# A graph network's sheaf pass: parameters of a group ahead of its sums, sums and additions one group further back, window starts loaded eight at a time

## The chip, the cores and the metric

The kernel runs on one core of one Trainium2 chip. The metric is the device time of one execution in microseconds. The kernel before takes 10,899.2 us, the median of three runs (10,898.4 to 10,900.6). Times inside the kernel come from one profiled execution.

## The reference

Four graph layers follow one another over 12,500 nodes with 64 features and 212,500 edges sorted by target, each behind a layer norm and a ReLU and each added to its input: two mean aggregations (SAGE), a sheaf diffusion, a linear edge convolution and a GIN. Only the sheaf layer matters here. For every edge it computes:

```
hidden = relu([x_i, x_j] @ mlp1 + b1), and the same with i and j exchanged
6 parameters each = hidden @ mlp2 + b2       -> lower triangle of a 4 x 4 matrix, unit diagonal
F_ve, F_ue = orthogonal factor (QR) of the two 4 x 4 matrices
message (4 x 16) = F_ve^T F_ue x_j, scaled by the two degrees' roots
sum of the messages over the edges with the same target i; ELU; combined with x
```

## The kernel before, in words

Edges are worked in 208 groups of 1024, eight rows of 128 (`UT = 8`). The edges are sorted, so all targets of a group lie in a window of 128 nodes; its start is in `winI`. A loop body holds eight groups (`OCT`), here called a turn. Four engines and two DMA queues each run their own program over the groups and meet at semaphores; a program is written with a skew, so that in the visit of group e an engine also does later stages of earlier groups. `skewed_octets` sets the loops: the first eight visits unrolled, a loop of two turns, eight visits unrolled, then a loop of 22 turns. From the fourth turn on, pieces of node work (the layer's end for a chunk of 512 nodes) stand behind the visits: `front` on VectorE at the sixth to eighth visit (`take_lap`, `take_elu`, `norm_rows`), others on ScalarE, TensorE and SyncE. Groups alternate between two sets of buffers (`h = c % 2`) and four slots of gathered rows (`ring[c % 4]`). In the sheaf pass, in the visit of group e:

- GpSimd (L844 to L861) gathers the eight rows of 128 sources from HBM into a ring slot, once VectorE has finished the message of the group four back (`msg_ready`).
- SyncE (`hidden_inputs`) loads the group's relative targets (`relrow`) and the window's rows (`pqwin`).
- ScalarE (`step`, L1131): makes the transposed one-hot `oneT` of e from the spread targets, copies `qp` out of the gathered rows; then, for e-1, waits until the sums of e-3 are done (same `onehot` buffer), makes `nrel` and the one-hot with eight ACTIVATEs; then `hidden` of e, the one-hot's second half, `parameters` of e (copies of the 6 parameters from PSUM into `vecs` and `par`), and last the square roots of e-1 (`norms`).
- TensorE (`step`, L1507): spreads the targets of e over the partitions (`psC`); makes the parameters of e-1 in PSUM (`parP`), once VectorE has read the previous ones there (`par_read`); sums the messages of e-3 by its one-hot, 16 products in fp32, into `sums[0]` (tile `psA`); then the hidden inputs of e (`preT`).
- VectorE (`sheaf`, L1724): interleaves the vectors of e-1 (`vec`: the QR, from `q` = the PSUM copy and `p` = the SBUF copy `par` of the parameters) with the message of e-2 (`mes`: scaling, a product `prod`, four products with the gathered rows into `msg` and `rest4`). Near the end it calls `adding`: it loads the window's start of e-3 into a register and adds `sums[0]` into `acc` at that place. The last product into `rest4` signals `msg_ready`.

The order around the change is written out by hand; there is no planner. In the profile the helper `tt` (L1575) is the line of nearly all VectorE products, `mm` (L1211) that of TensorE's, and `copy` (L912) that of ScalarE's copies.

Of the kernel before, what the change touches and what calls it, by code (L numbers as in the profile page):

```python
# [6 lines left out]
I32 = mybir.dt.int32  # L7
# [4 lines left out]
P = 128  # L12
# [51 lines left out]
def gnn_kernel(nc, x, src, dst, edge_attr_16, W_l0, W_r0, b_l0, W_l1, W_r1, b_l1, W_out, b_out,  # L64
# [19 lines left out]
    with ctx:  # L84
# [41 lines left out]
        winI = sb("winI", [P, NG], I32)  # L126
# [390 lines left out]
        def _(sp):  # L517
# [189 lines left out]
            def sorted_():  # L707
# [12 lines left out]

                def hidden_inputs(e):

                    held(sp, sp_turns, (rel_spread, e.nth(1)))
                    rows_ = tab_rel[bass.ds(e.scaled(OCT * UT, e.c * UT), UT), :]
                    sp.dma_start(relrow, rows_.rearrange("(o t) p -> o (t p)", o=1)).then_inc(rel_in, 16)
                    start = sp.value_load(winI[0:1, bass.ds(e.index(), 1)], min_val=0, max_val=N - P)

                    held(sp, sp_turns, (preT_ready, e.nth(NCH - 1)))
                    sp.dma_start(pqwin[e.h][:, :], tab_parts[bass.ds(start, P), :]).then_inc(pq_in[e.h], 16)
# [96 lines left out]
                skewed_octets(sp, sheaf_inputs, lambda: None,  # L826
# [83 lines left out]
        def _(act):  # L910
# [193 lines left out]
            def sorted_():  # L1104
# [26 lines left out]
                def step(hid, vec):  # L1131
                    if hid:

                        n = hid.nth(NCH + 1)
                        act.wait_ge(rel_spread, hid.nth(2))
                        act.wait_ge(preT_ready, hid.nth(NCH))
                        ac.add(nc.scalar.activation(oneT, psC[:, :], ACT.Abs, bias=negp[:, :]))
                        ac.wait()
                        nc.scalar.activation(oneT, oneT, ACT.Relu, bias=1.0, scale=-1.0).then_inc(oneT_ready, 1)
                        held(act, act_turns, (landed[hid.r], hid.landed(SHEAF)))  # L1140
                        copy(qp[:, :, :], ring[hid.r][:, :, C:C + 2 * H]).then_inc(qp_ready, 1)
                    if vec:
                        h = vec.h
                        act.wait_ge(summed[h], vec.summed(SHEAF))
                        ac.add(nc.scalar.activation(nrel[h][:, :], rel[:, vec.cols()], ACT.Copy, scale=-1.0))
                        ac.wait()
                        for u in range(UT):
                            last = nc.scalar.activation(onehot[h][:, u, :], iotaB[:, :], ACT.Abs,  # L1148
                                                        bias=nrel[h][:, u:u + 1])
                        ac.add(last)  # L1150
                    if hid:
                        hidden(n)
                    if vec:
                        ac.wait()
# [16 lines left out]
                def back(s, j):  # L1171
                    if s == 1:
# [3 lines left out]
                skewed_octets(act, lambda e: step(e, e.before(1) if e.c else None),  # L1176
                              lambda: step(None, Group(0, NG - 1)), front, back,
# [31 lines left out]
        def _(pe):  # L1209
# [257 lines left out]
            def sorted_():  # L1467
# [39 lines left out]
                def step(hid, vec, add):  # L1507
                    if hid:
                        held(pe, pe_turns, (rel_in, hid.scaled(16 * OCT, 16 * (hid.c + 1))))
                        for t in range(2):  # L1510
                            last = mm(psC[:, t * 512:(t + 1) * 512], onesB[:, :], relrow[:, t * 512:(t + 1) * 512])
                        last.then_inc(rel_spread, 1)
                    if vec:
                        held(pe, pe_turns, (par_read, vec.nth(1 + NCH)))
                        parameters(vec.nth(NCH + 1))
                    if add:
                        held(pe, pe_turns, (msg_ready[add.h], add.pairs(3)))
                        held(pe, pe_turns, (added[1 - add.h], add.scaled(4, (add.c + 1) // 2 + 1 + NPAIR * SHEAF)))
                        held(pe, pe_turns, (onehot_ready[add.h], add.pairs(1 + NPAIR * SHEAF)), (added[add.h], add.summed(SHEAF)))
                        for n, lhs in enumerate((msg[add.h], rest4[add.h])):  # L1520
                            for u in range(UT):
                                last = mm(sums[0][0:C, :], lhs[:, u, :], onehot[add.h][:, u, :], start=(n + u == 0),
                                          stop=(n == 1 and u == UT - 1))
                        last.then_inc(summed[add.h], 1)
                    if hid:
# [12 lines left out]
                        last.then_inc(preT_ready, 1)  # L1538

                def trail():  # L1540
                    step(None, Group(0, NG - 1), Group(0, NG - 3))
                    step(None, None, Group(0, NG - 2))
                    step(None, None, Group(0, NG - 1))

                skewed_octets(pe, lambda e: step(e, e.before(1) if e.c else None, e.before(3) if e.c > 2 else None), trail,
# [24 lines left out]
        def _(dve):  # L1570
# [17 lines left out]
            v.memset(X[:, nfull:NB, :], 0.0).then_inc(padded, 1)  # L1588
            v.memset(narrow[C:C + 1, :], 0.0).then_inc(cleared, 1)
# [63 lines left out]
            def windows_start():  # L1653
# [3 lines left out]
                v.tensor_copy(winI[:, :], winF)  # L1657
# [66 lines left out]
            def sheaf(vec, mes, adding=None, tiles=UT, scratch=in_sbuf, raw=None, halves=None):  # L1724
# [66 lines left out]
                if vec:  # L1791
                    dve.wait_ge(dve_chain, vs)
                    ch.add(tt(coefs[:, :, 1], coefs[:, :, 0], spare_[:, :, 0], ALU.subtract))
                    vs = ch.value()
                if mes:
                    dve.wait_ge(dve_chain, ms)
                    product(0, total)
# [47 lines left out]
                if adding:  # L1845
                    adding()
# [309 lines left out]
            def sorted_():  # L2156
# [7 lines left out]
                def window_start(e):  # L2164
                    return dve.value_load(winI[0:1, bass.ds(e.index(), 1)], min_val=0, max_val=N - P)  # L2165
# [71 lines left out]

                def step(vec, mes, add_):
                    def adding():
                        add(SHEAF, add_, window_start(add_))  # L2240
# [3 lines left out]
                    if mes:  # L2244
# [3 lines left out]
                          adding if add_ and mes else None, scratch=in_psum, raw=parP,  # L2248
                          halves=(msg[mes.h], rest4[mes.h]) if mes else None)

                def trail():
                    step(Group(0, NG - 1), Group(0, NG - 2), Group(0, NG - 3))
                    step(None, Group(0, NG - 1), Group(0, NG - 2))
                    step(None, None, Group(0, NG - 1))

                skewed_octets(dve, lambda e: step(*(e.before(n) if e.c >= n else None for n in (1, 2, 3))), trail,
# [48 lines left out]
```

## Time and profile before

| | |
|---|---|
| profiled execution | 10,899.9 us, span 10,898.1 us |
| VectorE busy over the span | 4546.7 us (42%) |
| GpSimd busy | 7772.3 us (71%) |
| TensorE busy | 6063.0 us (56%) |
| ScalarE busy | 2102.0 us (19%) |
| DMA | 424.95 MB, mean 39 GB/s |

The shares are averages over five edge passes with different limits. The page's slices of 272 us show VectorE at one to four tenths except in slices 17 to 25, the sheaf pass, where it is at eight. There TensorE stands at seven tenths, ScalarE at six, GpSimd at six to seven, and the granted TensorE clock at eight tenths of full speed. A stretch is read from its own waits: "idle before, released by" says what ended an engine's idle time, and "issue" means that no other engine's event in the profile ended it.

### The profile page before, as it was taken

What the parts mean: (1) busy time and instruction counts of PE and PEld (TensorE: products, weight loads), DVE (VectorE), ACT (ScalarE), POOL (GpSimd) and SP (SyncE); (2) the same over time, 40 slices, a digit from 0 to 9 for tenths busy, and PEclk for the clock granted to TensorE, in tenths of its full rate; (3) what the DMA queues carried; (4) which work ended last, traced back from release to release, by engine and by line L of the source; (5) the groups of instructions that cost most, each with busy time, mean ns of one, the idle gap of its engine ahead of it and who ended that gap; (6) DMA issues with size and microseconds to landing.
All of it is one profiled execution on the core that took longest, in us unless ns stands there. A gap on an engine that the chain in (4) does not pass through costs nothing.

```text
span 10898.1 us, 169011 instructions
## 1 busy us (share of the span) xinstructions
PE 6063.0 (56%) x33212; PEld 5077.9 (47%) x33212; DVE 4546.7 (42%) x11039; ACT 2102.0 (19%) x5704; POOL 7772.3 (71%) x8227
## 2 busy tenths in 40 slices
PE   3555555535555555877777775344444455555556
PEld 2444444434444544666666664333333333333334
DVE  4444444413333333888888885122222222222222
ACT  1000000000000001666666663000000001111111
POOL 4777777677777775766666665777777767777775
PEclk8666666656666665888888886555655556656655
DMA  4111111122222221211111111111111111111111
GB/s 53 30 32 30 31 31 31 29 53 59 60 59 60 59 60 42 43 41 41 41 41 41 41 41 29 29 29 29 29 30 29 29 30 34 35 34 34 34 35 38
DMA packets 600927, 424.95 MB, mean 39 GB/s; under 512 B 425325, under 2 KB 468401, under 8 KB 600193
## 3 DMA queue, kind: packets, MB, share of 16 engines
q0 software_dynamic: 262912, 350.68, 15.2%
q1 hardware_dynamic: 324273, 64.68, 3.1%
q14 instruction: 698, 5.72, 0.2%
q10 hardware_dynamic: 13008, 3.28, 0.2%
q8 instruction: 36, 0.59, 0.0%
HBM read 386.43 MB, written 31.54 MB: 38 GB/s over the span
## 4 chain that ended last, share of the span: by engine, by line
POOL 51%; issue 24%; DVE 10%; PE 9%; ACT 3%; DVEq 1%; DMA 1%; POOLq 0%; SPq 0%; ACTq 0%
POOL ringS L861 26%; POOL srcI L861 12%; POOL dstI L861 12%; PE psA L1211 7%; ACT onehot L1148 2%; PE psD L1211 1%; DVE prod L1575 1%; PE psB L1211 1%; DVEq L2165 1%; DVE psB L1575 1%; DVE onehot L1575 1%; DVE work L1575 1%; DVE vecs L1575 1%; DVE vecA L1575 1%; DVE psB L1753 1%
## 5 line engine op out<-in xcount | busy, mean ns | idle before, releaser
L861 POOL DMA_INDIRECT ringS<-tab_h,ixS x3328 | 3143.1, 944 | 1254.6 <-issue 1033.1
L1575 DVE TENSOR_TENSOR acc<-acc,psA 64x128 f32 (+2 forms) x1040 | 293.8, 282 | 4136.2 <-PE psA L1211 4020.5
L1211 PE MATMUL psA<-onehot,msg 128*64 128x128 f32 x6656 | 1425.2, 404 | 1056.0 <-DVE onehot L1575 733.9
L1211 PE MATMUL psA<-onehot,ringS 128*65 128x128 f32 (+2 forms) x4992 | 1114.0, 415 | 1586.8 <-DVE onehot L1575 858.3
L861 POOL DMA_INDIRECT srcI<-tab_h,ixS x1664 | 1571.7, 945 | 507.4 <-issue 506.8
L1211 PEld LDWEIGHTS psA<-onehot,msg 128*64 128x64 f32 x6656 | 1285.3, 216 | 1312.6 <-issue 1310.7
L861 POOL DMA_INDIRECT dstI<-tab_h,ixS x1560 | 1473.4, 944 | 475.7 <-issue 475.4
L1211 PEld LDWEIGHTS psA<-onehot,ringS 128*65 128x65 f32 (+2 forms) x4992 | 1023.0, 257 | 1655.1 <-issue 1655.0
L1575 DVE TENSOR_TENSOR onehot<-psD,rel 128x1024 f32<-128x1024 f32 x832 | 1015.2, 1220 | 249.9 <-issue 249.9
L861 POOL DMA_INDIRECT ringS<-tab_sheaf,ixS x832 | 791.7, 952 | 459.0 <-issue 238.8
L1211 PE MATMUL psA<-onehot,srcI 128*65 128x128 f32 (+2 forms) x2496 | 559.2, 417 | 766.1 <-DVE onehot L1575 538.7
L1211 PE MATMUL psA<-onehot,dstI 128*65 128x128 f32 (+2 forms) x2340 | 527.8, 417 | 757.7 <-DVE onehot L1575 469.5
L1211 PEld LDWEIGHTS psA<-onehot,srcI 128*65 128x65 f32 (+2 forms) x2496 | 513.3, 259 | 804.2 <-issue 804.2
L1211 PEld LDWEIGHTS psA<-onehot,dstI 128*65 128x65 f32 (+2 forms) x2340 | 478.6, 256 | 797.4 <-issue 797.4
L912 ACT ACTIVATE stH<-hT 64x512 f32 (+3 forms) x75 | 47.2, 629 | 3362.9 <-DVE acc L1575 3362.9
L861 POOL DMA_INDIRECT srcI<-tab_sheaf,ixS x416 | 394.5, 948 | 233.1 <-issue 140.8
L1575 DVE TENSOR_TENSOR work<-psD,shared 128x1024 bf16<-128x1024 f32 x416 | 489.9, 1219 | 118.1 <-issue 118.1
L1148 ACT ACTIVATE onehot<-iotaB,nrel 128x128 f32<-128x128 bf16 x1664 | 508.6, 388 | 6.8
L861 POOL DMA_INDIRECT dstI<-tab_sheaf,ixS x416 | 396.1, 952 | 129.1 <-issue 125.3
L1211 PE MATMUL psA<-onehot,rest 128*64 128x128 f32 x3328 | 479.8, 307 | 0.0
L1211 PEld LDWEIGHTS psA<-onehot,rest 128*64 128x64 f32 x3328 | 467.9, 164 | 0.0
L1211 PE MATMUL psC<-webd,hreT 128*128 128x512 f32 x416 | 319.7, 860 | 95.2 <-ACT hreT L912 95.2
(253 smaller groups left out, 8252.3 us busy)
## 6 DMA issues: line engine op xcount, KB each, us to landing
side<-tab_h SPq DMA_DIRECT2D x9984, 0.2 KB
ringS<-tab_h,ixS POOLq DMA_INDIRECT x3328
side<-tab_h SPq DMA_DIRECT2D x3328, 0.5 KB
srcI<-tab_h,ixS POOLq DMA_INDIRECT x1664
dstI<-tab_h,ixS POOLq DMA_INDIRECT x1560
ringS<-tab_sheaf,ixS POOLq DMA_INDIRECT x832
attr<-in_edge_attr SPq DMA_DIRECT2D x207, 64.0 KB
srcI<-tab_sheaf,ixS POOLq DMA_INDIRECT x416
```

What stands on the lines that cost most here:

```text
L861: pool.indirect_dma_start(slot, None, table[:, :], bass.IndirectOffsetOnAxis(ap=index, axis=0))\
L912: return nc.scalar.activation(out_, in_, ACT.Copy)
L1148: last = nc.scalar.activation(onehot[h][:, u, :], iotaB[:, :], ACT.Abs, bias=nrel[h][:, u:u + 1])
L1211: return nc.tensor.matmul(out_, lhsT, rhs, start=start, stop=stop)
L1575: return v.tensor_tensor(out_, a, b, op)
L1753: ch.add(v.reciprocal(inverse, sc[2][:, 0:S, :]))
L2165: return dve.value_load(winI[0:1, bass.ds(e.index(), 1)], min_val=0, max_val=N - P)
```

## The change

TensorE's visit of e now begins with the hidden inputs of e, then spreads the targets of e+1 (a first spread stands ahead of the pass), makes the parameters of e in the same visit, and sums e-3. The parameters wait until ScalarE has copied the ones before (`par_copied`) instead of until VectorE has read them (`par_read`). ScalarE makes the one-hot of e-2 instead of e-1, the square roots stay with e-1. VectorE adds the sums of e-4 instead of e-3, ahead of the first message product instead of behind the squares, and reads all parameters from the SBUF copy (`raw=None`). The window starts of eight groups are loaded into registers at the turn's first visit; `winI` has four empty places in front for the skew. SyncE loads one more row of targets at the end.

VectorE, one step of the first turn, before: the end of a step, `vecA` are the squares, `rest40` the last message product.

```order
L1575 TENSOR_TENSOR msg0<-psA,msg0 128x512 [waits dve_chain]
L1575 TENSOR_TENSOR vecs1<-vecB,psB 128x16x8 [waits dve_chain]
L1575 TENSOR_TENSOR vecA<-vecs1 128x256 [waits dve_chain]
L2165 TENSOR_LOAD winI
L2165 ISA x2
L1575 ISA [waits summed1,added0,added1]
L1575 TENSOR_TENSOR acc<-acc,psA 64x128
L1719 TENSOR_REDUCE sc3<-vecA 128x64 [waits dve_chain]
L1575 TENSOR_TENSOR rest40<-psB,ringS0 128x512 [waits dve_chain]
```

The addition stands between the squares and their reduction, with a load of the register ahead of it. VectorE now, the same kind of step in the last visits; the first message product is `msg0<-psB,srcI`.

```order
L1728 TENSOR_REDUCE psB<-prod 128x128 [waits dve_chain]
L1583 TENSOR_TENSOR psB<-psB,diag 128x16 [waits dve_chain]
L1583 ISA [waits summed0,added1,added0]
L1583 TENSOR_TENSOR acc<-acc,psA 64x128
L1583 TENSOR_TENSOR msg0<-psB,srcI 128x512 [waits dve_chain]
L1583 TENSOR_TENSOR vecs1<-psB,par1 128x16 [waits dve_chain]
L1583 TENSOR_TENSOR psA<-psB,srcI 128x512
```

The addition stands ahead of the first message product, and no load is with it. The load stands at the start of a turn, here behind the branch into the first loop:

```order
L415 UNCONDITIONAL_BRANCH
L415 ISA
L2250 TENSOR_LOAD winI
L2250 ISA x16
L2260 ISA
L1754 REGISTER_ALU [waits landed2]
L1583 TENSOR_TENSOR psB<-par1 128x16x2 [waits par_copied]
```

One load and sixteen register instructions come before the turn's first product. TensorE in the loop, before, around the inputs of a group of odd number (`pqwin1`); `w2bd` and `narrow` mark the parameters, `onehot` the sums.

```order
L1211 MATMUL psD<-shared,pqwin1 32x128 x12
L1211 MATMUL psD<-ident,qp 128x128
L365 REGISTER_ALU
L1211 MATMUL psC<-shared,onesB 128x512 [waits rel_in]
L1211 MATMUL psC<-shared,onesB 128x512
L1211 MATMUL psD<-narrow,ones 128x96 [waits par_read,hid_ready]
L1211 MATMUL psD<-w2bd,hreT 128x48 x2
L365 REGISTER_ALU [waits msg_ready1]
L1211 MATMUL psA<-onehot1,msg1 64x128 [waits added0,onehot_ready1,added1]
L1211 MATMUL psA<-onehot1,msg1 64x128 x7
L1211 MATMUL psA<-onehot1,rest41 64x128 x8
```

The same place now:

```order
L1218 MATMUL psD<-shared,pqwin1 32x128 x12
L1218 MATMUL psD<-ident,qp 128x128
L366 REGISTER_ALU
L1218 MATMUL psC<-shared,onesB 128x512 [waits rel_in]
L1218 MATMUL psC<-shared,onesB 128x512
L1218 MATMUL psD<-narrow,ones 128x96 [waits par_copied,hid_ready]
L1218 MATMUL psD<-w2bd,hreT 128x48 x2
L366 REGISTER_ALU
L1218 MATMUL psA<-onehot0,msg0 64x128 [waits msg_ready0,added1,onehot_ready0,added0]
L1218 MATMUL psA<-onehot0,msg0 64x128 x7
L1218 MATMUL psA<-onehot0,rest40 64x128 x8
```

The cyclic order of inputs, spread, parameters and sums is the same; the sums behind an odd group's parameters are those of the other buffer set, one group further back, and the parameters wait for another semaphore.

The diff, cut to its core:

```diff
...
+        SKEW = 4
+        winI = sb("winI", [P, NG + OCT], I32)
...
+                def relative(e, first):
+                    held(sp, sp_turns, (rel_spread, e.nth(1)))
+                    rows_ = tab_rel[bass.ds(first, UT), :]
+                    sp.dma_start(relrow, rows_.rearrange("(o t) p -> o (t p)", o=1)).then_inc(rel_in, 16)
+
                 def hidden_inputs(e):
-
-                    held(sp, sp_turns, (rel_spread, e.nth(1)))
-                    rows_ = tab_rel[bass.ds(e.scaled(OCT * UT, e.c * UT), UT), :]
-                    sp.dma_start(relrow, rows_.rearrange("(o t) p -> o (t p)", o=1)).then_inc(rel_in, 16)
-                    start = sp.value_load(winI[0:1, bass.ds(e.index(), 1)], min_val=0, max_val=N - P)
+                    relative(e, e.scaled(OCT * UT, e.c * UT))
+                    start = sp.value_load(winI[0:1, bass.ds(e.nth(SKEW), 1)], min_val=0, max_val=N - P)
...
-                def step(hid, vec):
+                def step(hid, vec, row):
...
-                    if vec:
-                        h = vec.h
-                        act.wait_ge(summed[h], vec.summed(SHEAF))
-                        ac.add(nc.scalar.activation(nrel[h][:, :], rel[:, vec.cols()], ACT.Copy, scale=-1.0))
+                    if row:
+                        h = row.h
+                        act.wait_ge(summed[h], row.summed(SHEAF))
+                        ac.add(nc.scalar.activation(nrel[h][:, :], rel[:, row.cols()], ACT.Copy, scale=-1.0))
...
+                def trail():
+                    step(None, Group(0, NG - 1), Group(0, NG - 2))
+                    step(None, None, Group(0, NG - 1))
+
+                skewed_octets(act, lambda e: step(e, e.before(1) if e.c else None, e.before(2) if e.c > 1 else None),
+                              trail, front, back,
...
-                def step(hid, vec, add):
-                    if hid:
-                        held(pe, pe_turns, (rel_in, hid.scaled(16 * OCT, 16 * (hid.c + 1))))
-                        for t in range(2):
-                            last = mm(psC[:, t * 512:(t + 1) * 512], onesB[:, :], relrow[:, t * 512:(t + 1) * 512])
-                        last.then_inc(rel_spread, 1)
-                    if vec:
-                        held(pe, pe_turns, (par_read, vec.nth(1 + NCH)))
-                        parameters(vec.nth(NCH + 1))
-                    if add:
-                        held(pe, pe_turns, (msg_ready[add.h], add.pairs(3)))
-                        held(pe, pe_turns, (added[1 - add.h], add.scaled(4, (add.c + 1) // 2 + 1 + NPAIR * SHEAF)))
-                        held(pe, pe_turns, (onehot_ready[add.h], add.pairs(1 + NPAIR * SHEAF)), (added[add.h], add.summed(SHEAF)))
-                        for n, lhs in enumerate((msg[add.h], rest4[add.h])):
-                            for u in range(UT):
-                                last = mm(sums[0][0:C, :], lhs[:, u, :], onehot[add.h][:, u, :], start=(n + u == 0),
-                                          stop=(n == 1 and u == UT - 1))
-                        last.then_inc(summed[add.h], 1)
+                def spread_rel(e):
+                    held(pe, pe_turns, (rel_in, e.scaled(16 * OCT, 16 * (e.c + 1))))
+                    for t in range(2):
+                        last = mm(psC[:, t * 512:(t + 1) * 512], onesB[:, :], relrow[:, t * 512:(t + 1) * 512])
+                    last.then_inc(rel_spread, 1)
+
+                def step(hid, add):
...
+                        spread_rel(hid.before(-1))
+                        held(pe, pe_turns, (par_copied, hid.nth(NCH)))
+                        parameters(hid.nth(NCH + 1))
+                    if add:
...
+                    for n in (3, 2, 1):
+                        step(None, Group(0, NG - n))
+
+                spread_rel(Group(0, 0))
...
-                v.tensor_copy(winI[:, :], winF)
+                v.tensor_copy(winI[:, SKEW:SKEW + NG], winF)
...
                     vs = ch.value()
+                if adding:
+                    adding()
                 if mes:
                     dve.wait_ge(dve_chain, ms)
...
                     vs = ch.value()
-                if adding:
-                    adding()
                 if vec:
                     dve.wait_ge(dve_chain, vs)
...
+                begins = []
+
+                def window_starts(e):
+                    _, begins[:] = nc.values_load_multi_w_load_instructions(winI[0:1, bass.ds(e.nth(0), OCT)],
+                                                                            engines=[dve.engine], min_val=0, max_val=N - P)
+
                 def step(vec, mes, add_):
                     def adding():
-                        add(SHEAF, add_, window_start(add_))
+                        add(SHEAF, add_, begins[(add_.c + SKEW) % OCT])
 
                     if add_ and not mes:
                         adding()
...
                         dve.wait_ge(landed[mes.r], mes.landed(SHEAF))
                     sheaf((vec.nth(NCH + 1), vec.h) if vec else None,
                           (mes.nth(NCH + 1), mes.h, ring[mes.r], msg[mes.h][:, :, :], msg_ready[mes.h]) if mes else None,
-                          adding if add_ and mes else None, scratch=in_psum, raw=parP,
+                          adding if add_ and mes else None, scratch=in_psum, raw=None,
                           halves=(msg[mes.h], rest4[mes.h]) if mes else None)
 
+                def visit(e):
+                    if e.s == 0:
+                        window_starts(e)
+                    step(*(e.before(n) if e.c >= n else None for n in (1, 2, 4)))
+
                 def trail():
-                    step(Group(0, NG - 1), Group(0, NG - 2), Group(0, NG - 3))
-                    step(None, Group(0, NG - 1), Group(0, NG - 2))
+                    window_starts(Group(0, NG))
+                    step(Group(0, NG - 1), Group(0, NG - 2), Group(0, NG - 4))
+                    step(None, Group(0, NG - 1), Group(0, NG - 3))
+                    step(None, None, Group(0, NG - 2))
                     step(None, None, Group(0, NG - 1))
 
-                skewed_octets(dve, lambda e: step(*(e.before(n) if e.c >= n else None for n in (1, 2, 3))), trail,
+                skewed_octets(dve, visit, trail,
...
```

## Rows read from the trace of the kernel before

**Rows 1.** Two stretches: us, busy us (instructions) by engine, PEclk, DMA, GB/s.
```profile
4356.00:4635.00 279.00, 221.02 (x1811) 186.24 (x1812) 245.31 (x811) 192.64 (x571) 207.22 (x218) 0.82 0.21 43
4700.00:6500.00 1800.00, 1352.22 (x10974) 1146.87 (x10972) 1542.40 (x5070) 1211.38 (x3461) 1209.70 (x1272) 0.80 0.20 41
```

**Rows 2.** VectorE's waits, 4700 to 6500 us: total, times, longest.
```profile
DVE acc L1575 <- issue: 89.9, 159, 0.7
DVE psB L1575 <- ACT par L912: 61.1, 55, 2.2
```

**Rows 3.** TensorE's waits in the same stretch.
```profile
PE psA L1211 <- DVE rest L1575: 255.9, 114, 4.5
```

**Rows 4.** VectorE in time, a step's end: start us, us, engine, line.
```profile
5796.35 0.42 DVE L1575 TENSOR_TENSOR vecA<-vecs 128x256 f32<-128x256 f32 x1
5797.36 0.28 DVE L1575 TENSOR_TENSOR acc<-acc,psA 64x128 f32 x1 [0.59 <-issue]
5797.56 0.40 DVE L1719 TENSOR_REDUCE sc<-vecA 128x64 f32<-128x256 f32 x1
```

**Rows 5.** SyncE around a load of 32 values, next pass.
```profile
6921.83 0.23 SPq L757 DMA_DIRECT2D side<-tab_h  x1
...
6924.39 0.68 SPq L757 DMA_DIRECT2D side<-tab_h  x2
```

**Rows 6.** TensorE's sums of two groups; their stretches with granted clock.
```profile
5789.11 3.57 PE L1211 MATMUL psA<-onehot,msg 128*64 128x128 f32 x16 [1.01 <-DVE rest L1575]
5792.52 1.91 PE L1211 MATMUL psA<-onehot,rest 128*64 128x128 f32 x16
...
5869.17 1.96 PE L1211 MATMUL psA<-onehot,msg 128*64 128x128 f32 x16
...
5789.10:5792.50 3.40, 3.39 (x16) 0.50 0.21 44
5869.20:5872.90 3.70, 3.68 (x33) 1.00 0.22 47
```

**Rows 7.** ScalarE in order of time, behind the second of these sums.
```profile
5872.50 0.40 ACT L912 ACTIVATE qp<-srcI 128x256 f32<-128x256 f32 x1
...
5877.50 0.30 ACT L912 ACTIVATE par<-psD 128x96 f32<-128x96 f32 x1
```

**Rows 8.** GpSimd's gathers at three places.
```profile
5795.77 0.94 POOL L861 DMA_INDIRECT ringS<-tab_sheaf,ixS  x1 [0.30 <-issue]
...
5831.60 0.94 POOL L861 DMA_INDIRECT ringS<-tab_sheaf,ixS  x1 [1.74 <-DVE rest L1575]
...
5878.16 0.94 POOL L861 DMA_INDIRECT dstI<-tab_sheaf,ixS  x1 [0.30 <-issue]
5879.41 0.94 POOL L861 DMA_INDIRECT dstI<-tab_sheaf,ixS  x1 [0.30 <-issue]
```

**Rows 9.** VectorE: four step starts (reciprocals), an end, a message product.
```profile
5758.73 0.56 DVE L1753 RECIPROCAL psB<-sc 128x64 f32<-128x64 f32 x1
...
5821.30 0.54 DVE L1753 RECIPROCAL psB<-sc 128x64 f32<-128x64 f32 x1
...
5830.10 0.67 DVE L1575 TENSOR_TENSOR rest<-psB,ringS 128x512 f32<-128x512 f32 x1
...
5870.16 0.55 DVE L1753 RECIPROCAL psB<-sc 128x64 f32<-128x64 f32 x1
...
5879.75 0.55 DVE L1753 RECIPROCAL psB<-sc 128x64 f32<-128x64 f32 x1
...
5882.54 0.69 DVE L1575 TENSOR_TENSOR msg<-psB,ringS 128x512 f32<-128x512 f32 x1
```

**Rows 10.** ScalarE, a copy that waited for gathered rows.
```profile
5881.98 0.42 ACT L912 ACTIVATE qp<-dstI 128x256 f32<-128x256 f32 x1 [0.56 <-DMA dstI<-tab_sheaf,ixS]
```

**Rows 11.** One product from PSUM (count, busy, mean ns) and from SBUF.
```profile
L1575 DVE TENSOR_TENSOR diag<-psD,vecs 128x16 f32<-128x16 f32 x159 | 27.9, 175 | 0.0
...
4328.00 0.18 DVE L1575 TENSOR_TENSOR diag<-par,vecs 128x8 f32<-128x8 f32 x1
```

More of the change, by code:

```diff
@@ L125, in gnn_kernel @@
                  for h in range(2)]
-        winI = sb("winI", [P, NG], I32)
+        SKEW = 4
+        winI = sb("winI", [P, NG + OCT], I32)
         acc = sb("acc", [P, NPAD])
@@ L824, in sheaf_inputs @@
                         refill(SHEAF, e)
-                skewed_octets(sp, sheaf_inputs, lambda: None,
+                skewed_octets(sp, sheaf_inputs, lambda: relative(Group(0, NG), 0),
                               lambda s, j: load_xr(j, B) if s == 5 else None,
@@ L1152, in step @@
                         hidden(n)
-                    if vec:
+                    if row:
                         ac.wait()
@@ L1175, in sorted_ @@
                 act.wait_ge(stored, stores(B, SHEAF, NCH))
-                skewed_octets(act, lambda e: step(e, e.before(1) if e.c else None),
-                              lambda: step(None, Group(0, NG - 1)), front, back,
+                def trail():
[3 more added lines that the diff above has]
+                              trail, front, back,
                               lambda u, part: ac.enter(u, 3 * OCT), ac.leave)
@@ L1505, in sorted_ @@
                 pe.wait_ge(node["loop_T_copied"], at("loop_T_copied", 2, NCH - 1))
-                def step(hid, vec, add):
-                    if hid:
-                        held(pe, pe_turns, (rel_in, hid.scaled(16 * OCT, 16 * (hid.c + 1))))
-                        for t in range(2):
-                            last = mm(psC[:, t * 512:(t + 1) * 512], onesB[:, :], relrow[:, t * 512:(t + 1) * 512])
-                        last.then_inc(rel_spread, 1)
-                    if vec:
-                        held(pe, pe_turns, (par_read, vec.nth(1 + NCH)))
-                        parameters(vec.nth(NCH + 1))
-                    if add:
-                        held(pe, pe_turns, (msg_ready[add.h], add.pairs(3)))
-                        held(pe, pe_turns, (added[1 - add.h], add.scaled(4, (add.c + 1) // 2 + 1 + NPAIR * SHEAF)))
-                        held(pe, pe_turns, (onehot_ready[add.h], add.pairs(1 + NPAIR * SHEAF)), (added[add.h], add.summed(SHEAF)))
-                        for n, lhs in enumerate((msg[add.h], rest4[add.h])):
-                            for u in range(UT):
-                                last = mm(sums[0][0:C, :], lhs[:, u, :], onehot[add.h][:, u, :], start=(n + u == 0),
-                                          stop=(n == 1 and u == UT - 1))
-                        last.then_inc(summed[add.h], 1)
+                def spread_rel(e):
[4 more added lines that the diff above has]
+                def step(hid, add):
                     if hid:
@@ L1538, in step @@
                         last.then_inc(preT_ready, 1)
+                        spread_rel(hid.before(-1))
+                        held(pe, pe_turns, (par_copied, hid.nth(NCH)))
+                        parameters(hid.nth(NCH + 1))
+                    if add:
+                        held(pe, pe_turns, (msg_ready[add.h], add.pairs(3)))
+                        held(pe, pe_turns, (added[1 - add.h], add.scaled(4, (add.c + 1) // 2 + 1 + NPAIR * SHEAF)))
+                        held(pe, pe_turns, (onehot_ready[add.h], add.pairs(1 + NPAIR * SHEAF)), (added[add.h], add.summed(SHEAF)))
+                        for n, lhs in enumerate((msg[add.h], rest4[add.h])):
+                            for u in range(UT):
+                                last = mm(sums[0][0:C, :], lhs[:, u, :], onehot[add.h][:, u, :], start=(n + u == 0),
+                                          stop=(n == 1 and u == UT - 1))
+                        last.then_inc(summed[add.h], 1)
                 def trail():
[L1541 to L1545, printed above, removed]
+                    for n in (3, 2, 1):
+                        step(None, Group(0, NG - n))
+                spread_rel(Group(0, 0))
+                skewed_octets(pe, lambda e: step(e, e.before(3) if e.c > 2 else None), trail,
                               lambda s, j: mix3(j, B) if s == 4 else None,
@@ L1588, in _ @@
             v.memset(X[:, nfull:NB, :], 0.0).then_inc(padded, 1)
+            v.memset(winI[:, :], 0)
             v.memset(narrow[C:C + 1, :], 0.0).then_inc(cleared, 1)
@@ L2164, in window_start @@
                 def window_start(e):
-                    return dve.value_load(winI[0:1, bass.ds(e.index(), 1)], min_val=0, max_val=N - P)
+                    return dve.value_load(winI[0:1, bass.ds(e.nth(SKEW), 1)], min_val=0, max_val=N - P)
                 def one_hot(k, e):
```

## The prediction

> **What bounds the kernel now.** I read the page's slices first: they place the sheaf pass, the only stage that the change edits, at about 4356 to 6680 us, with VectorE at eight tenths. The table by stretch comes next [rows 1]: in 1800 us of its steady part VectorE is busy 1542.4 us, GpSimd 1209.7, ScalarE 1211.4, and TensorE's granted clock averages 0.80. So VectorE is nearest to a bound, yet idle for 258 us. VectorE's waits say where [rows 2]: 89.9 us in 159 places before the `acc` addition, with no other engine named ("issue") and 61.1 us at a step's first product, ended by ScalarE's copy of the parameters. (A gap behind the branch of the loop over eight groups is the largest other part; the change leaves it.) 159 additions are 159 groups, so a group costs 11.32 us and a turn of the loop 90.6 us. TensorE's waits complete it [rows 3]: 255.9 us in 114 places, sums that wait for VectorE's last product `rest`. This closes a ring: `rest`, the sums, ScalarE's one-hot (it waits until the sums have left its buffer), the hidden activation queued behind that, TensorE's parameters, ScalarE's copies, VectorE's next step. The 61.1 us are what this ring is longer than VectorE's own step.
>
> **The load of the window start.** Rows 4 show a step's end: the squares `vecA` start at 5796.35, the addition follows 0.59 us of nothing at 5797.36, the reduction `sc` at 5797.56. From `vecA` to `sc` are 1.21 us. The addition's own 0.20 is moved, not removed, and without the load `sc` would follow `vecA` after its 0.42: 1.21 - 0.20 - 0.42 = 0.59 us at most. The addition's three waits remain in a new place, behind a reduction that can hide their decoding; if it does not, the saving falls to 0.3. I take 0.5, so 4.0 us per turn. One load of eight values takes its place per turn. Nearest rows [rows 5]: SyncE's load of 32 values leaves 2.33 us between two of its transfers (end 6922.06, next 6924.39), against 0.59 for one value on VectorE. Interpolated, 0.59 + 7 x (2.33 - 0.59)/31 = 1.0 us; the bounds are 0.6 and 2.3. It stands at the turn's start, behind the branch, where nothing hides it.
>
> **The waits.** TensorE's cyclic order hardly changes: inputs, spread, parameters, sums. But the sums behind the parameters of group e are now for e-3 instead of e-2: VectorE finished their message one whole step earlier, and their one-hot is as old. So they no longer wait for `rest`. The trace has such a case [rows 6]: sums that start at 5869.17 without idle time, sixteen message instructions in 1.96 us, all done by 5872.9, 3.7 us at a granted clock of 1.00 (2.4 GHz). Ordinarily they follow 1.01 us of waiting at 5789.11, take 3.57 us for the same sixteen at 0.50 (1.2 GHz), and end at 5794.43, 5.3 us. With the sums early, ScalarE goes from its copy of `qp` at 5872.50 to the end of `par` at 5877.80 [rows 7], 5.3 us, without a wait for the sums. Then the 61.1 us go: 61.1/159 x 8 = 3.1 us per turn. What is late next is the gather.
>
> **GpSimd.** A gather instruction starts every 1.25 us (5878.16, 5879.41 [rows 8]), eight to a group: 10.0 us. A group's slot is free when the message of four groups back is done, 0.83 us behind VectorE's `rest` (end 5830.77 [rows 9], start 5831.60 [rows 8]). From there to VectorE's first use: 0.83, then 9.7 for eight gathers, 1.6 to land (last end 5880.35 [rows 8], `qp` at 5881.98 [rows 10]), 5.3 on ScalarE: 17.4 us. VectorE covers this with two steps. A plain step without waits is 9.59 us (5870.16 to 5879.75 [rows 9]), 9.1 after the change. Two are 18.2, so a single gather is in time by 0.7 us, but each further one loses 10.0 - 9.1 = 0.9. Of a turn's five plain steps the first three run free, the fourth waits 0.4, the fifth 0.9; the three steps that also carry node work are longer than 10 us and let GpSimd catch up. I charge 1.3 us per turn, with 0 and 4.5 (all five) as ends.
>
> **The early addition.** It moves from the end of VectorE's step to its first third, ahead of the message product that overwrites the buffer which the sums read; that product starts 2.8 us behind the step's reciprocal (5879.75, 5882.54 [rows 9]). Queued behind it are the rest of the step, and with that GpSimd's slot and ScalarE's square roots. In a step that starts on time the sums end well before it. In a step that waited for its parameters, they start 1.0 us ahead of the reciprocal (5869.17 [rows 6], 5870.16 [rows 9]) and end 2.7 us behind it if they take 3.7, 4.3 if they take 5.3: a stall of 0 to 1.5. For the two late steps per turn I charge 1.0 together, with ends 0 and 3.0.
>
> **SBUF copies.** Four instructions a group read `par` in SBUF instead of PSUM. The trace has one of them in both forms [rows 11]: 175 ns from PSUM over 16 elements, 0.18 us from SBUF over 8 in the node stage. I take nothing; with 0.05 us per group to either side the ends are 10 us in all. The Trainium skill (VectorE: DVE Perf Modes, The TRN2 errata) gives VectorE a fixed 58 cycles for an SBUF source and 120 for a PSUM source; 62 cycles at 0.96 GHz over four instructions and 208 groups would be 54 us less, an estimate from that page. The rows show no such gap. The new wait for `par_copied` ahead of the parameters is for a copy one group back, and hides behind the wait for the hidden activation. ScalarE's and SyncE's work stays the same; one more spread, one more step at the end and a memset at the start cost about 2 us together.
>
> **Sum.** Per turn: -4.0 + 1.0 - 3.1 + 1.3 + 1.0 = -3.8 us. Node work starts behind the first 27 groups, so 181 groups or 22.6 turns get this: -86 us. The first 27 groups take 279 us [rows 1], 10.33 each; GpSimd at 10.0 leaves at most 0.3 of it, 9 us, of which I take 4. With +2 at the ends: -88 us. The profiled execution took 10,899.9 us (span 10,898.1 and 1.8 around it), which gives 10,812 us; the median of the runs, 10,899.2, lies 0.7 lower.
>
> **Rivals.**
> - *VectorE alone decides.* The four slots absorb GpSimd's lag and the addition never stalls: -4.0 + 1.0 - 3.1 = -6.1 per turn, -138 and -4: 10,758 us. For it: in the long steps GpSimd idles and has room. Against: 17.4 of 18.2 us leave it little.
> - *The gathers keep most of it.* All five plain steps go at GpSimd's 10.0: -4.0 + 1.0 - 3.1 + 4.5 = -1.6 per turn, -36; with the load at 2.3, -0.3 and -7: 10,864 to 10,893 us. For it: a `qp` that waits for gathered rows is there already [rows 10]. Against: the long steps reset the lag each turn. That TensorE isn't what delays the parameters, so that the change leaves the 61.1 us where they are, comes out at the same place: -4.0 + 1.0 + 1.3 = -1.7, 10,861 us.
> - *Slower: VectorE's reads hold GpSimd.* The four instructions, some 0.19 us each, now have two SBUF inputs. If a gather instruction stood still under each, GpSimd would need 10.0 + 0.76 = 10.8 us a group. Ahead of the two long steps a turn's six steps take 10.43 us each (5758.73 to 5821.30 [rows 9]) and would take 10.8: +2.2. The long ones lose their loads, -1.0, the turn gains one, +1.0: +2.2 per turn, +50, and (10.8 - 10.33) x 27 = +13: 10,963 us. It decides from 10.43 us per gathered group on, a hold of 0.1 us for each of the four. Against: the gather from 5795.77 [rows 8] takes its usual 0.94 though `vecA`, with both inputs in SBUF, starts under it at 5796.35 [rows 4]. The Trainium skill (SBUF — State Buffer, Who interferes with whom) states that a VectorE instruction with two SBUF inputs contends with a GpSimd instruction that reads SBUF. By that rule this rival could hold; the one overlap in the rows shows no delay.
>
> **How the numbers follow.** Forecast 0.55 (own range 10,780 to 10,850, from the ends of load, gather and addition); VectorE alone 0.15; the gathers keep most 0.20; GpSimd held 0.07; something else that is slower 0.03. About 0.2%, 22 us, is what a measurement of this kernel can tell from no change. Faster than that, below 10,877, are the forecast, the first rival and a little over half of the second: 0.82. Within it lies the rest of the second: 0.09. Slower: 0.09 (the last two, rounded). The range of 8 in 10 goes from the first rival to the middle of the second, 10,755 to 10,880.
>
> **What would show it.** Right: no idle time by "issue" before `acc` in the pass; sums directly behind the parameter products, near 3.7 us; VectorE's wait for `par` a third of what it was or less, and what is left of it preceded by a `qp` that waits for gathered rows; a gap at each turn's start some 1 us longer; turns near 86.8 us. Wrong: an addition that waits a microsecond per step for the sums; gathers longer than 0.95 us; plain steps still near 9.6 us, which would refute the load; turns that keep their 90 us while both waits are gone, which would give the bound to GpSimd.

## The result, and the profile after

The changed kernel takes 10,934.9 us (median of 7 runs, 10,924.5 to 10,946.0) against 10,898.4 for the kernel before (7 runs): a ratio of 1.0033, interval 1.0021 to 1.0044. It is 36 us slower where 88 us less were forecast. Its profiled span is 10,933.0 us, 34.9 more than before.

The starts of a VectorE instruction that occurs once per step give the length of a turn. In the timeline of the kernel before, two reciprocals lie 21 turns apart:

```profile
4735.67 0.54 DVE L1753 RECIPROCAL psB<-sc 128x64 f32<-128x64 f32 x1
...
6635.97 0.54 DVE L1753 RECIPROCAL psB<-sc 128x64 f32<-128x64 f32 x1
```

The same two in the changed kernel:

```profile
4737.19 0.55 DVE L1762 RECIPROCAL psB<-sc 128x64 f32<-128x64 f32 x1
...
6670.29 0.55 DVE L1762 RECIPROCAL psB<-sc 128x64 f32<-128x64 f32 x1
```

1900.30 and 1933.10 us are 90.5 and 92.1 us per turn. 32.8 of the 34.9 us arise there, turn by turn, and 1.5 were there before the first of these rows. So what has to be explained is why a turn didn't fall to the 86.8 us that were forecast.

The stretch of [rows 1], after (same columns):

```profile
4700.00:6500.00 1800.00, 1409.09 (x10832) 1174.72 (x10832) 1517.35 (x4981) 1199.79 (x3412) 1191.64 (x1255) 0.77 0.17 40
```

VectorE is busy 25 us less than in [rows 1] and does 89 instructions less in the same time: it waits more. Its waits after, to compare with [rows 2]:

```profile
DVE psB L1583 <- issue: 107.6, 19, 5.9
DVE acc L1583 <- PE psA L1218: 57.4, 57, 2.0
DVE psB L1583 <- ACT par L915: 56.5, 20, 2.9
```

And the one wait of the kernel before that answers to the first of these, the gap behind the loop's branch:

```profile
DVE psB L1575 <- issue: 54.8, 20, 2.9
```

The wait by "issue" before `acc` (89.9 us) is gone, as forecast. Three things eat it up. The gap at a turn's start grew from 2.74 us (54.8/20) to 5.66 (107.6/19). The wait for `par` hardly shrank, from 61.1 to 56.5 us, though it is now one wait of 2.8 us per turn instead of 55 small ones. And the addition now waits for TensorE's sums, 57.4 us. The stretch holds 159 additions before and 156 after, so per turn of eight: -4.5 (loads), +2.9 (gap), -0.2 (`par`), +2.9 (sums): +1.1 of the +1.6. Of the rest, +0.3 each come from VectorE's wait for ScalarE's exponentials in the node work and from the reads of `par` in SBUF (both below 0.1 us per step).

**The gap.** The view of a single source line shows what the sequencer of VectorE does there (operation, count, ns min/median/max). The load's line after:

```profile
L2250 DVEq FUSED_REGOPS  x152: 183/183/196, 4763.9 to 6424.5; - x152
L2250 DVEq SEQ_ASSERT  x152: 23/23/29, 4764.1 to 6424.7; - x152
L2250 DVEq TENSOR_LOAD <-winI x19: 600/609/617, 4763.3 to 6421.9; - x19
```

The load itself takes 0.61 us for eight values. Behind it stand, for each value, a register operation of 183 ns and an assertion of 23 ns: the check that the start lies in its range. 0.61 + 8 x 0.206 = 2.26 us, and with the pauses between these instructions 2.9. These are the sixteen ISA instructions that the order of the changed kernel lists behind the load. The kernel before shows their price on its own line (of the two register operations per load there, the shorter stands ahead of the load and the longer, up to 190 ns, is the check's):

```profile
L2165 DVEq FUSED_REGOPS  x318: 57/127/190, 4710.7 to 6499.9; - x159
L2165 DVEq SEQ_ASSERT  x159: 23/23/23, 4700.0 to 6490.4; - x159
L2165 DVEq TENSOR_LOAD <-winI x159: 300/305/317, 4710.8 to 6499.5; - x159
```

**The one wait for par.** It stands at the same place of every turn. The timeline there, all engines (start us, us, engine, line; in brackets the idle time and what ended it):

```profile
5427.14 3.68 PE L1218 MATMUL psA<-onehot,msg 128*64 128x128 f32 x16
...
5430.61 2.50 PE L1218 MATMUL psA<-onehot,rest 128*64 128x128 f32 x16
...
5433.05 0.63 PE L1227 MATMUL psB<-ident,dstI 128*64 128x128 f32 x4
5433.25 0.28 DVE L1583 TENSOR_TENSOR acc<-acc,psA 64x128 f32 x1 [0.79 <-PE psA L1218]
...
5433.87 0.59 ACT L915 ACTIVATE hT<-psB 64x512 f32 x1 [4.68 <-PE psB L1227]
...
5437.18 0.38 PE L1218 MATMUL psD<-shared,pqwin 128*32 128x128 bf16 x12 [3.51 <-ACT qp L915]
...
5442.30 0.30 DVE L1583 TENSOR_TENSOR psB<-par 128x32 f32<-128x32 f32 x2 [2.86 <-ACT par L915]
```

ScalarE's copy `hT` belongs to the node work. It waits 4.68 us for four transposes of TensorE (`psB<-ident,dstI`, from `turn_h3` behind the visit `s == 1`), and these stand behind the sums. Queued behind `hT` on ScalarE are the transposed one-hot and `qp` of the next group, so TensorE idles 3.51 us for its inputs and VectorE 2.86 us for `par`. In the kernel before, the same three instructions:

```profile
5413.52 0.60 PE L1220 MATMUL psB<-ident,dstI 128*64 128x128 f32 x4
...
5416.76 3.42 PE L1211 MATMUL psA<-onehot,msg 128*64 128x128 f32 x16 [0.29 <-issue]
...
5417.14 0.60 ACT L912 ACTIVATE hT<-psB 64x512 f32 x1
```

There the transposes precede the sums and `hT` doesn't wait. The change moved parameters and sums to the end of TensorE's visit; the node pieces stay behind the visit, and so have come to stand behind the sums.

### The profile page after: what moved, and what is told of

The parts are those of the page before. It is cut to its first block, busy times and chain, and to the rows that moved or that the text cites. A ratio compares the mean times of both kernels' runs of the same rounds, so it can differ in the third digit from the quotient of the medians.

```text
span 10933.0 us, 168310 instructions
## 1 busy us (share of the span) xinstructions
PE 6148.0 (56%) x33214; PEld 5128.8 (47%) x33214; DVE 4547.2 (42%) x11040; ACT 2110.9 (19%) x5704; POOL 7775.4 (71%) x8227
## 4 chain that ended last, share of the span: by engine, by line
POOL 41%; issue 22%; PE 18%; DVE 12%; ACT 3%; DVEq 2%; DMA 1%; POOLq 0%; SPq 0%; ACTq 0%
POOL ringS L864 21%; PE psA L1218 12%; POOL srcI L864 10%; POOL dstI L864 10%; PE psD L1218 3%; DVE work L1583 3%; DVE onehot L1583 3%; PE psB L1218 2%; ACT onehot L1151 1%; DVEq L2174 1%; PE psC L1218 1%; DVE vecA L1583 1%; DVEq L2250 1%; DVE psB L1583 1%; DVE vecs L1583 0%
## 5 line engine op out<-in xcount | busy, mean ns | idle before, releaser
L1218 PE MATMUL psA<-onehot,msg 128*64 128x128 f32 x6656 | 1389.7, 396 | 812.7 <-DVE onehot L1583 752.6
L1218 PEld LDWEIGHTS psA<-onehot,msg 128*64 128x64 f32 x6656 | 1246.7, 211 | 1066.2 <-issue 1053.0
```

What stands on the lines that cost most here:

```text
L1218: return nc.tensor.matmul(out_, lhsT, rhs, start=start, stop=stop)
```

## The experiments

The table gives for each kernel the ratio to the kernel before, run on the same chip, and the mean length of 20 turns, between two reciprocals of its timeline that lie 20 turns apart. The chip of the last four ran the kernel before in 10,916.6 us, that of the first four in 10,898.3, so I compare ratios across them and not microseconds; no other kernel ran on both. A turn's length comes from one profiled execution and moves by 0.1 to 0.2 us with the turn that one starts from; the profiled executions of "no range check" and "seven gathers" lie 9 and 13 us below the medians of their kernels.

| kernel | time, us | ratio | turn, us |
|---|---|---|---|
| before | 10,898.3 | 1 | 90.5 |
| changed | 10,934.9 | 1.0033 | 92.2 |
| changed, transposes ahead | 10,897.0 | 1.0000 (0.9991 to 1.0009) | 90.0 |
| changed, no range check | 10,866.1 | 0.9973 (0.9963 to 0.9982) | 88.9 |
| before, load of eight | 10,895.2 | 0.9997 (0.9988 to 1.0006) | 90.3 |
| before, transposes behind | 11,004.3 | 1.0099 (1.0083 to 1.0114) | 95.2 |
| changed, ahead and no check | 10,849.6 | 0.9940 (0.9927 to 0.9954) | 87.7 |
| before, load of eight, no check | 10,866.3 | 0.9955 (0.9941 to 0.9968) | 88.7 |
| changed, ahead, seven gathers | 10,834.7 | 0.9926 (0.9912 to 0.9939) | 87.6 |
| changed, single loads early | 10,907.5 | 0.9991 (0.9982 to 1.0000) | 90.3 |

**The transposes ahead of the sums.**

```diff
                         parameters(hid.nth(NCH + 1))
+                    if between:
+                        between()
                     if add:
...
+                    step(e, e.before(3) if e.c > 2 else None,
+                         (lambda: turn_h3(e.u, B)) if e.s == 1 and e.c >= OCT * (LEAD + 1) else None)
...
```

> The changed kernel, with the four node transposes of the second visit put back ahead of TensorE's sums. Theory A: they are what ScalarE's copy hT waits 4.7 us for, and the late inputs behind it make both the wait for par at the fourth visit (2.85 us a turn) and the waits of the addition for the sums (2.98 us a turn). Both go: a turn of 92.1 us falls to about 86.4, some 125 us in all, 10,810 us. Theory B, the gathers hold the parameters back: the wait moves to qp on gathered rows, turns stay near 90 us or above, 10,890 to 10,935. Theory C, the early place of the addition makes its own stalls: only the wait for par goes, turns of 89.3 us, 10,872.

Theory B by the time and by the turns (10,897 us, 90.0 us per turn). Of theory A only half holds: the wait for `par` goes, 7.4 us in place of 56.5. But the addition waits longer for the sums, 72.8 us, and ScalarE's copies of `qp` now wait for gathered rows 187 us in 100 places, five per turn, where the changed kernel shows 65 us:

```profile
DVE acc L1589 <- PE psA L1218: 72.8, 62, 2.6
...
DVE psB L1589 <- ACT par L915: 7.4, 7, 1.6
```

```profile
ACT qp L915 <- DMA srcI<-tab_sheaf,ixS: 75.0, 40, 4.0
ACT qp L915 <- DMA ringS<-tab_sheaf,ixS: 71.8, 40, 2.8
...
ACT qp L915 <- DMA dstI<-tab_sheaf,ixS: 40.6, 20, 2.6
```

Taking the node work's delay away uncovered the gathers.

**No range check.** The option that leaves out the check of the loaded values is set; the sixteen instructions are gone, the load stays.

```diff
...
-                                                                            engines=[dve.engine], min_val=0, max_val=N - P)
+                                                                            engines=[dve.engine], min_val=0, max_val=N - P,
+                                                                            skip_runtime_bounds_check_because="setup clamps the starts to 0..N - P")
...
```

> The changed kernel; the range check of the eight loaded window starts is left out, so the load stands without its 16 register instructions. Theory A, those instructions are most of the 2.9 us by which the gap at a turn's start grew: the gap falls from 5.66 to about 3.4 us, 2.3 us in each of 26 turns, 60 us in all, 10,875 us. Theory B, the price is the load's own latency (or fetching behind the branch): gap and time stay, 10,935.

Theory A: 68.8 us less than the changed kernel. VectorE's waits in the same stretch show the gap at 70.0/20 = 3.5 us, so the load alone costs 0.8:

```profile
DVE psB L1583 <- issue: 70.0, 20, 3.7
```

**The load of eight in the kernel before.** `winI` gets its empty places in front and the load at the turn's first visit, as in the change; order, waits and the place of the addition stay as before.

```diff
-                        add(SHEAF, add_, window_start(add_))
+                        add(SHEAF, add_, begins[(add_.c + SKEW) % OCT])
```

> The kernel before, with the load of eight window starts per turn in place of one per visit, and nothing else of the change. Theory A, the load costs 2.9 us a turn and the single loads were worth 0.5 each, but not in the two steps that then wait for par: -3.2 + 2.9, about -0.3 a turn, 10,880 to 10,900 us, near 10,892. Theory as predicted, 1.0 us for the load and 4.0 saved: -3.0 a turn, 10,831.

Theory A; the predicted price is refuted. The waits before the additions are gone (3.8 us are left of 89.9), the gap is 113.5/20 = 5.7 us, and the wait for `par` has grown from 61.1 to 94.6 us:

```profile
DVE psB L1576 <- issue: 113.5, 20, 5.9
DVE psB L1576 <- ACT par L913: 94.6, 70, 3.1
```

**The transposes behind the sums in the kernel before.** `turn_h3` is called in the next visit, behind parameters and sums.

> The kernel before, with the four node transposes put behind the parameters and sums that follow them, the place that they have in the changed kernel. Theory A, this place alone delays ScalarE: hT waits 3 to 5 us a turn, VectorE's wait for par grows by 2 to 3 us a turn, 10,940 to 10,965 us. Theory B, the place is of no account without the other edits: 10,898.

Theory A, more strongly than expected: 106 us. `hT` waits 5.4 us per turn, and VectorE's wait for `par` is 145.7 us. The waits of the two engines:

```profile
DVE psB L1581 <- ACT par L912: 145.7, 57, 5.9
...
ACT hT L912 <- PE psB L1220: 97.0, 18, 5.7
```

**Both mended: transposes ahead, no range check.** The two edits above together.

> The changed kernel with both edits: the transposes ahead of the sums, and no range check of the eight loaded starts. Theory A, with the transposes ahead the gathers set the pace in the plain steps, and the gap at a turn's start is time in which GpSimd catches up: the gains do not add, turns of 88 to 88.9 us, 10,840 to 10,866 us, near 10,855. Theory B, they are independent: 38 + 69 us less than the changed kernel, 10,828, turns of 87.9 or less.

Theory B, by the ratio and the turn. The chip was another: 0.9940 x 10,898.3 is 10,833 us, and the turn, 87.7 us, is 1.2 shorter than without the transposes' move and 2.3 shorter than with the check. (The interval of the ratio, 10,819 to 10,848 us, takes in the lower end of theory A's range; its turns of 88 to 88.9 us don't come.) So GpSimd takes little or nothing of the gain back. Late gathers are still there, though. The timeline at a plain step:

```profile
5161.94 0.42 ACT L915 ACTIVATE qp<-ringS 128x256 f32<-128x256 f32 x1 [2.00 <-DMA ringS<-tab_sheaf,ixS]
...
5162.68 0.38 PE L1218 MATMUL psD<-shared,pqwin 128*32 128x128 bf16 x12 [1.56 <-ACT qp L915]
...
5166.62 3.23 PE L1218 MATMUL psA<-onehot,msg 128*64 128x128 f32 x16
...
5169.69 1.91 PE L1218 MATMUL psA<-onehot,rest 128*64 128x128 f32 x16
...
5171.83 0.28 DVE L1589 TENSOR_TENSOR acc<-acc,psA 64x128 f32 x1 [1.31 <-PE psA L1218]
```

`qp` waits for rows, the inputs wait for `qp`, the sums start late and end late, and the addition waits. Here a late gather shows in VectorE's waits under the name of the sums. Over the stretch these are 3.7 us per turn:

```profile
DVE acc L1589 <- PE psA L1218: 76.2, 70, 2.1
```

**The kernel before with the load of eight and no check.**

> The kernel before with the load of eight starts per turn and without its range check, nothing else of the change. Theory A, the check is 2.2 us of the turn's gap here too: from the 10,895 us of the same kernel with the check to about 10,845 (turns of 88.1 us), so that moving sums and additions back was worth less than nothing. Theory B, the ring over rest and the sums holds these turns at 90.3 and the gap was cover: 10,885 to 10,895.

Theory A by the ratio (0.9955 x 10,898.3 = 10,849 us), but not its conclusion: beside the mended change, which has the same load without the check, its turn is 1.0 us longer and its time 17 us. So what is left of the change (sums and additions one group back, parameters of the same visit, SBUF copies) gains 1.0 us per turn once the transposes are in their place. Here VectorE waits for `par` instead, 5.5 us per turn, where the mended change waits 3.7 us per turn for the sums:

```profile
DVE psB L1576 <- ACT par L913: 110.6, 62, 2.7
```

**Seven gathers.** The last of a group's eight gathers is left out in this pass, with the counts that wait for them.

```diff
-                        for t in range(UT - (k in BESIDE and s == OCT - 1)):
+                        for t in range(UT - (k == SHEAF or s == OCT - 1)):
```

> The changed kernel with the transposes ahead of the sums, and one of the eight gathers of a group left out in this pass (these rows keep what lies in them), so that GpSimd needs 8.75 us a group instead of 10.0. Theory A, gathers that come late are what still holds that kernel: the waits of qp for rows (9.4 us a turn) and of the addition for the sums (3.5 us a turn) go to near nothing, turns fall from 90.1 to some 86.6 us, 10,815 to 10,825 us. Theory B, the early place of the addition makes its stalls by itself: they stay above 2.5 us a turn, 10,880 or more.

Theory A for the most part: by the ratio the time is 10,818 us, the waits of `qp` for rows fall from 187 us to 14, the turn from 90.0 to 87.6. The addition's wait for the sums falls from 72.8 to 32.4 us:

```profile
DVE acc L1589 <- PE psA L1218: 32.4, 46, 2.4
```

1.6 us per turn stay with the gathers nearly in time. I put them down to the addition's early place; that is argued and not shown, for no run puts the addition back alone.

**Single loads at the addition's new place.**

```diff
-                        add(SHEAF, add_, begins[(add_.c + SKEW) % OCT])
+                        add(SHEAF, add_, window_start(add_))
```

> The changed kernel with a load of one window start ahead of each addition, at the addition's new place, in place of the load of eight per turn. Theory A, a single load costs there what it cost at the old place, 0.55 us: 4.4 more and 2.9 less per turn, 10,955 to 10,970 us. Theory B, the reduction ahead of it and the stalls for the sums cover it: the gap at a turn's start falls to 2.7 us and nothing else grows, 10,870 us.

Nearer to B: 0.9991 x 10,898.3 is 10,888 us, 46 less than the changed kernel. The gap is back at 2.7 us, and a single load ahead of the addition, check included, delays it by 0.39 us in 111 of the 160 places while in the other 49 places the sums come last and it shows no delay of its own:

```profile
DVE psB L1583 <- issue: 54.6, 20, 2.9
DVE acc L1583 <- PE psA L1218: 47.8, 49, 2.1
DVE acc L1583 <- issue: 42.8, 111, 0.7
```

With the range check in force, eight single loads are cheaper at this place than one load of eight.

## Why the prediction was wrong

- **The load, the first step that failed.** "Interpolated, 0.59 + 7 x (2.33 - 0.59)/31 = 1.0 us; the bounds are 0.6 and 2.3." It measured 2.9, outside the bounds. The step priced the reading of the values and gave no price to the sixteen register instructions behind it, which the order of the changed kernel shows. Without them the load alone costs 0.8 us. The upper bound could not show them: the trace of SyncE's load of 32 values [rows 5] has no assertion on that line, and the kernel names no range there:

```profile
L755 SPq TENSOR_LOAD <-sideI x51: 2024/2047/2137, 6906.4 to 7893.8; - x51
```

The other end, the 0.59 of a single load, has one check in it. The saving was in order, 4.5 us per turn against 4.0: steps without node work and without waits took 9.6 us before and take 9.1 now, as forecast.
- **The waits, the second.** "TensorE's cyclic order hardly changes: inputs, spread, parameters, sums." It looked at the edge work alone. The transposes of the node work stand between two visits, and their neighbours changed. The 61.1 us for `par` were forecast to vanish; 56.5 came back by this way, and with the transposes ahead of the sums 7.4 are left. The kernel before with the transposes behind, at +106 us, shows that the place alone suffices.
- **Sums directly behind the parameters, near 3.7 us.** In 138 of 157 groups they do follow without a wait; the others, one per turn, wait for the previous addition, which the gap at the turn's start has made late:

```profile
PE psA L1218 <- DVE acc L1583: 40.1, 18, 2.5
```

But they aren't short: over the stretch the sums of a group last 5.4 us in the median, before the change 5.3. The 3.7 us of [rows 6] were read from a rare case: 19 of 159 ran at a granted clock of about 1.00 before, 31 of 157 after, and those take 3.7 us. The rows above at 5427.14 and 5430.61 end 5.97 us after their start. Two stretches with their granted clock (last column but two) show 1.00 (2.4 GHz) while the inputs are made, and 0.50 (1.2 GHz) for the message products; ahead of these TensorE had waited 2.55 us for `qp`, until 5422.74, and 0.70 us for the hidden activation, until 5425.49:

```profile
5421.00:5425.00 4.00, 2.05 (x30) 1.13 (x30) 3.97 (x17) 3.94 (x13) 2.84 (x4) 1.00 0.10 27
...
5427.20:5430.60 3.40, 3.40 (x17) 3.40 (x17) 3.30 (x11) 0.91 (x7) 2.49 (x4) 0.50 0.18 43
```

- **The early addition and the gathers.** Both show, and both sizes are short. Forecast: 1.0 and 1.3 us per turn. With the transposes ahead the addition waits 72.8/20 = 3.6 us per turn, of which 1.6 remain with seven gathers, so some 2.0 belong to the gathers. The 1.3 did not follow from its own numbers either: 18.2 - 17.4 is 0.8, and if each further step loses 0.9, the second of five plain steps is 0.1 us late and three more wait 0.9 each, 2.8 us per turn.
- **The sum of these terms.** Against the forecast of -3.8 us per turn the changed kernel is 5.4 us too long: 1.9 by the load, 2.9 by the wait for `par`, 0.6 by the wait for the sums, 0.3 each by the SBUF reads and the exponentials, less 0.5 by the loads that were saved, 5.5 together. The -4 us for the first groups didn't come either: from the pass's first reciprocal to its 31st are 314.6 us before and 316.4 after. With the transposes in place and no check, the kernel lies within the forecast's range, 10,833 us by its ratio. The 102 us between it and the changed kernel are the two things that were not read. Its turn is 2.8 us shorter than before and not 3.8, mainly because it waits 3.7 us for the sums where 2.3 stood in the sum. Beside the kernel before with the same load it is 1.0 us shorter, near the -0.8 that the terms other than the load add up to. That nearness is in good part luck: in this pair 5.2 us of the wait for `par` are gone, not 3.1, and the waits for the sums are 3.7 us, not 2.3, so the two errors cancel.
- **The rival on the slower side** was the wrong one; of the 0.09 for a slower kernel, 0.03 stood for something else, and that is what came. GpSimd isn't held by VectorE's reads: a gather took 951, 948 and 953 ns in the three kinds of slot before and 951, 951 and 946 after. The rule of the Trainium skill (SBUF — State Buffer, Who interferes with whom) lets one expect a delay; these means show none.
- **SBUF copies.** They are three instructions per group and not four. The product `diag` and the first of the other two before:

```profile
L1575 DVE TENSOR_TENSOR psB<-psD,par 128x32 f32<-128x32 f32 x159 | 30.6, 192 | 116.2 <-ACT par L912 61.1 <-issue 54.8
L1575 DVE TENSOR_TENSOR diag<-psD,vecs 128x16 f32<-128x16 f32 x159 | 27.9, 175 | 0.0
```

and after, with both inputs in SBUF:

```profile
L1583 DVE TENSOR_TENSOR psB<-par 128x32 f32<-128x32 f32 x156 | 31.0, 199 | 164.1 <-issue 107.6 <-ACT par L915 56.5
L1583 DVE TENSOR_TENSOR diag<-par,vecs 128x16 f32<-128x16 f32 x156 | 30.5, 196 | 0.0
```

The SBUF forms take 7 and 21 ns longer, and the third product 14 (172 and 186 ns): 0.34 us per turn, some 9 us over the pass and inside the bounds given. The Trainium skill (VectorE: DVE Perf Modes, The TRN2 errata) has the SBUF source as the faster one; for these small products the measurement says the opposite.

Two things stay open. The 7 runs of the changed kernel spread over 21 us and the 7 of the kernel before over 4 (26 later ones over 12); no run was made to find out why. And what the sums' waits would be at the higher granted clock was not measured.

## What to carry to other kernels

When pieces of one engine's program change places, list everything that stands between them, also what belongs to other work: a piece that isn't touched is moved when its neighbours are. A load into registers costs what the sequencer does with each value, so look at the line's own instructions, not at the gap around one load, and batch only what is fixed per load. And where a wait is named after an engine, follow it back to the first engine that is late: with the transposes in place, 2.0 of the 3.6 us per turn that VectorE waited for the sums were late gathers.

## What was not expected of the hardware

One value takes 0.30 us to load into a register and eight take 0.61; the check of a value takes 0.18 + 0.02 us on VectorE's sequencer, and VectorE's products stand still behind it. A single load with its check left 0.57 us of idle time (89.9/159) behind the 0.42 us squares and 0.39 us behind the reductions at the early place, and none of its own where the addition had to wait for the sums anyway.
